# A four-layer kernel: state space tables without copies, statistics after the last ranking round, expert weights fetched later

### What does this kernel compute?

```python
# layer 1: top-32 cross attention -> FiLM, a diagonal state space filter, an FFN
scores = einsum('bthd,bghd->bhtg', Q, K) / sqrt(32)          # 4 heads
topv, topi = top_k(scores, 32); probs = softmax(topv)
c_t = einsum('btg,bgd->btd', scatter(probs, topi).mean(heads), V)
x = layernorm(x_text) * (1 + gate * scale_in) + gate * shift_in
powers = exp(dt * A * arange(L))                             # 256 channels x 64 states
K = 2 * einsum('dn,dnl->dl', C * (exp(dt * A) - 1) / A, powers).real
y = irfft(rfft(x) * rfft(K)) + x * D_skip
xt = x_text + y * (1 + gate * scale_out) + gate * shift_out
xt = layernorm(xt + gelu(layernorm(xt) @ W1 + b1) @ W2 + b2)
# layer 2: four fast feed-forward trees around one attention
# layer 3: 16-head cross attention, softmax over the keys, output projection
# layer 4: mixture of 8 experts, 4 per token, and a shared expert
```

### What does the change do?

It does four things in the first stage: the tables' first entries are set by GpSimd and their second entries are written where they are computed, without copies; the two halves of each G block are written by ScalarE from VectorE's product; the last multiplication of each half of the tables signals by itself; and the statistics of later batches stand behind the first half of the last ranking round. In the third layer SyncE waits for the gathered rows of two batches before it fetches the expert weights, and the maxima of two head groups share a tile, which is transposed once.

```diff
+                for t, one in ((zr, 1.0), (wr, 1.0), (zi, 0.0), (wi, 0.0)):
+                    pool.memset(t[:, 0, :], one).then_inc(g_blank, 1)
                 pool.memset(gr[:], 0.0).then_inc(g_blank, 1)
...
+                def blocks(n):
+                    act.wait_ge(g_blank, 6)
+                    act.wait_ge(g_made, n + 1)
+                    for h in range(2):
+                        q = slice(64 * h, 64 * h + 64)
+                        act.activation((gr, gi)[n][q, h], part[0][q, n * NCP:(n + 1) * NCP, :],
+                                       ACT.Copy).then_inc(g_set, 1)
...
                 act.wait_ge(core.loads[0], 16)
+                blocks(0)
                 x_normal(1)
+                blocks(1)
                 values_out(1)
...
-                    if ST <= i + 3 < B:
-                        x_stats(i + 3)
-                    if 0 <= i - 3 < NEXT - 1:
-                        next_stats(i - 3)
                     if has(b):
                         for r in (1, 2):
                             eight(b, r)
...
                         take(3, range(HALF))
+                    if ST <= i + 3 < B:
+                        x_stats(i + 3)
+                    if 0 <= i - 3 < NEXT - 1:
+                        next_stats(i - 3)
+                    if has(b):
                         shares_of(b)
...
                 def products():
                     wide = [P, NCP, HD]
-                    t0, t1 = (t[:, 0:NCP, :] for t in part)
...
+                    for n, (a, b, op) in enumerate(((cr, nci, ALU.add), (nci, cr, ALU.subtract))):
+                        t0, t1 = (t[:, n * NCP:(n + 1) * NCP, :] for t in part)
                         do.mark(dve.tensor_tensor(t0, zr[:], a, ALU.mult))
                         do.mark(dve.tensor_tensor(t1, zi[:], b, ALU.mult))
                         do.wait()
-                        for h in range(2):
-                            q = slice(64 * h, 64 * h + 64)
-                            do.mark(dve.tensor_tensor(out[q, h], t0[q], t1[q], op))
-                        do.wait()
-
-                for t in (zr, wr):
-                    do(dve.memset(t[:, 0, :], 1.0))
-                for t in (zi, wi):
-                    do(dve.memset(t[:, 0, :], 0.0))
-                do(dve.tensor_copy(cosb, zr[:, 1, :]))
-                do(dve.tensor_copy(sinb, zi[:, 1, :]))
-                z8 = powers(zr, zi, NCP, (cosb, sinb))
-                do(dve.tensor_copy(cosb, z8[0]))
-                do(dve.tensor_copy(sinb, z8[1]))
+                        dve.tensor_tensor(t0, t0, t1, op).then_inc(g_made, 1)
+
+                dve.wait_ge(g_blank, 4)
+                powers(zr, zi, NCP, after=(wr[:, 1, :], wi[:, 1, :]))
                 dve.wait_ge(core.loads[0], 16)
                 x_stats(1)
-                dve.wait_ge(g_blank, 2)
                 products()
+                dve.wait_ge(g_made, 2)
+                dve.wait_ge(g_set, 2)
...
+                dve.wait_ge(g_set, 4)
                 for n in range(2):
                     d = slice(n * HD // 2, (n + 1) * HD // 2)
                     extend(wr, wi, NA // 4, r8, i8, d)
-                    extend(wr, wi, NA // 2, r16, i16, d)
-                    dve.tensor_copy(sh, sq_).then_inc(tables, 1)
+                    extend(wr, wi, NA // 2, r16, i16, d, lambda ins: ins.then_inc(tables, 1))
+                    dve.wait_ge(tables, n + 1)
...
-        top = sb("max", [P, QC, ST, P])
+        top = sb("max", [P, HALVES, ST, P])
...
             def _(sp):
+                for b in range(2):
+                    sp.wait_ge(x_in[b], 16 * ST)
                 ahead.load(sp)
...
                     reached(dve, m_ps, b, n + 1)
-                    rows = qT[b % QK_SLOTS][:, 2 * n:2 * n + 2, :]
-                    dve.tensor_tensor(rows, (turns(b) if n else KEYS)[:], rows, ALU.add
-                                      ).then_inc(m_sb.s, 1)
+                    for c in (2 * n, 2 * n + 1):
+                        rows = qT[b % QK_SLOTS][:, c, :]
+                        last = dve.scalar_tensor_tensor(
+                            rows, (turns(b) if n else KEYS)[:, 0, :],
+                            own_rows[:, 1 - c % 2:2 - c % 2], rows, ALU.mult, ALU.add)
+                    last.then_inc(m_sb.s, 1)
...
-                    for c in range(2):
-                        for t in range(ST):
-                            last = pe.transpose((turns(b) if n else KEYS)[:, c, t * P:(t + 1) * P],
-                                                top[:, 2 * n + c, t, :], core.ident[:])
+                    for t in range(ST):
+                        last = pe.transpose((turns(b) if n else KEYS)[:, 0, t * P:(t + 1) * P],
+                                            top[:, n, t, :], core.ident[:])
```

More of the change, by code:

```diff
@@ L339, in first_stage @@
         chain, tables_built, picked = (core.sem("s4_" + n) for n in ("steps", "leaf_tables", "picks"))
-        asked, given, g_blank, khalf = (core.sem("s4_" + n) for n in (
-            "act_asked", "act_given", "G_blank", "K_half"))
+        asked, given, g_blank, khalf, g_made, g_set = (core.sem("s4_" + n) for n in (
+            "act_asked", "act_given", "G_blank", "K_half", "G_made", "G_blocks"))
         tables, kdone, kevac, fdone, spectrum_in = (core.sem("s4_" + n) for n in (
@@ L885, in exp, with cmul @@
                     do(dve.tensor_tensor(out, p, tint[:].bitcast(F32), ALU.mult))
-                def cmul(outr, outi, ar, ai, br, bi, t0, t1):
+                def cmul(outr, outi, ar, ai, br, bi, t0, t1, last=do):
                     do(dve.tensor_tensor(t0, ar, br, ALU.mult))
@@ L893, in cmul @@
                     do(dve.tensor_tensor(t1, ai, br, ALU.mult))
-                    do(dve.tensor_tensor(outi, t0, t1, ALU.add))
+                    last(dve.tensor_tensor(outi, t0, t1, ALU.add))
                 def csquare(outr, outi, ar, ai, t0, t1):
@@ L953, in _, with extend @@
                 do(dve.tensor_scalar(dci[:], dci[:], -1.0, None, ALU.mult))
-                def extend(tr, ti, have, br, bi, d=slice(0, HD)):
+                def extend(tr, ti, have, br, bi, d=slice(0, HD), last=do):
                     wide = [P, have, d.stop - d.start]
@@ L961, in extend, with powers @@
                          bi[:, d].unsqueeze(1).to_broadcast(wide),
-                         part[0][:, 0:have, d], part[1][:, 0:have, d])
-                def powers(tr, ti, count, base, square_last=True):
-                    br, bi = base
+                         part[0][:, 0:have, d], part[1][:, 0:have, d], last)
+                def powers(tr, ti, count, after=None):
+                    br, bi = tr[:, 1, :], ti[:, 1, :]
                     have, cur = 1, 0
                     while have < count:
[L969 to L974, removed]
+                        if have > 1:
                             extend(tr, ti, have, br, bi)
                         have *= 2
[L977 to L981, removed]
+                        if have == count and after is not None:
+                            out = after
+                        else:
+                            out = (sq[cur][:, 0, :], sq[cur][:, 1, :])
+                            cur = 1 - cur
+                        csquare(*out, br, bi, sh, sq_)
+                        br, bi = out
                     return br, bi, cur
@@ L985, in products @@
                     wide = [P, NCP, HD]
-                    t0, t1 = (t[:, 0:NCP, :] for t in part)
                     cr, nci = (t[:].unsqueeze(1).to_broadcast(wide) for t in (dcr, dci))
-                    for out, a, b, op in ((gr, cr, nci, ALU.add), (gi, nci, cr, ALU.subtract)):
+                    for n, (a, b, op) in enumerate(((cr, nci, ALU.add), (nci, cr, ALU.subtract))):
+                        t0, t1 = (t[:, n * NCP:(n + 1) * NCP, :] for t in part)
                         do.mark(dve.tensor_tensor(t0, zr[:], a, ALU.mult))
@@ L991, in products @@
                         do.wait()
-                        for h in range(2):
-                            q = slice(64 * h, 64 * h + 64)
-                            do.mark(dve.tensor_tensor(out[q, h], t0[q], t1[q], op))
-                        do.wait()
-                for t in (zr, wr):
-                    do(dve.memset(t[:, 0, :], 1.0))
-                for t in (zi, wi):
-                    do(dve.memset(t[:, 0, :], 0.0))
-                do(dve.tensor_copy(cosb, zr[:, 1, :]))
-                do(dve.tensor_copy(sinb, zi[:, 1, :]))
-                z8 = powers(zr, zi, NCP, (cosb, sinb))
-                do(dve.tensor_copy(cosb, z8[0]))
-                do(dve.tensor_copy(sinb, z8[1]))
+                        dve.tensor_tensor(t0, t0, t1, op).then_inc(g_made, 1)
+                dve.wait_ge(g_blank, 4)
+                powers(zr, zi, NCP, after=(wr[:, 1, :], wi[:, 1, :]))
                 dve.wait_ge(core.loads[0], 16)
                 x_stats(1)
-                dve.wait_ge(g_blank, 2)
                 products()
```

(8 more changed lines are left out.)

### What does the profiler show before the change?

The page is one execution under the profiler, slowest core; times in us unless marked ns, Lnnn a source line. Parts: engine busy times, 40 slices in busy tenths (PEclk is TensorE's granted clock), DMA queues, the critical chain, the costliest instruction groups (busy, mean ns, idle before and its releaser), DMA issues. The chain is left out here.

```text
span 1387.0 us, 24618 instructions
## 1 busy us (share of the span) xinstructions
PE 1183.4 (85%) x7104; PEld 862.8 (62%) x7108; DVE 887.7 (64%) x2537; ACT 581.6 (42%) x1106; POOL 475.9 (34%) x753
## 2 busy tenths in 40 slices
PE   1388799999987588899988949589999899999997
PEld 0286577877765467577767837456666555555564
DVE  7998989999932466666564547556766525353534
ACT  2115455666541223567763327246666521211120
POOL 2247444455555108837427237322120000000000
PEclk9658999999998899999998969779999999999999
DMA  9100000000000373496738516711010000000000
GB/s 260 37 2 1 1 1 1 1 1 1 1 1 1 77 252 99 143 288 218 253 100 267 158 46 107 200 36 17 9 16 2 1 0 1 15 0 15 0 16 15
DMA packets 92614, 92.25 MB, mean 67 GB/s; under 512 B 27080, under 2 KB 77770, under 8 KB 92492
## 3 DMA queue, kind: packets, MB, share of 16 engines
q1 hardware_dynamic: 80204, 65.59, 15.6%
q0 software_dynamic: 12288, 25.18, 7.1%
HBM read 76.05 MB, written 14.68 MB: 65 GB/s over the span
## 5 line engine op out<-in xcount | busy, mean ns | idle before, releaser
L3448 ACT ACTIVATE m_silu<-m_psG 128x512 f32<-128x512 f32 x48 | 28.7, 597 | 213.6 <-PE m_psU L3568 213.6
L3501 DVE TENSOR_TENSOR m_act<-m_silu,m_psU 128x512 f32<-128x512 f32 x48 | 33.0, 687 | 120.9 <-ACT m_silu L3448 105.7
L2212 PE MATMUL gq_psH<-gq_xT,gq_w 128*128 (+1 forms) x564 | 97.7, 297 | 5.5 <-issue 3.3
L2212 PEld LDWEIGHTS gq_psH<-gq_xT,gq_w 128*128 128x128 f32 x564 | 76.8, 196 | 31.9 <-issue 27.4
L2222 PE MATMUL gq_psY<-leaf_w,gq_hT 128*128 (+1 forms) x282 | 88.6, 396 | 5.7 <-DVE gq_hT L2098 5.5
L3568 PE MATMUL m_psG<-m_xnT,m_gate 128*128 128x512 f32 x192 | 90.6, 594 | 2.1 <-PEq L192 2.1
L3568 PE MATMUL m_psU<-m_xnT,m_up 128*128 128x512 f32 x192 | 90.2, 592 | 0.0
L2098 DVE SCALAR_TENSOR_TENSOR gq_hT<-gq_xT,unit_leaf,gq_act 128x128 f32<-128x128 f32 x141 | 49.7, 353 | 47.5 <-ACT gq_act L1930 27.2
L205 POOL TENSOR_SCALAR m_rstd<-m_mean_var 128x4 f32<-128x4 f32 x4 | 0.9, 232 | 229.7 <-DVE m_mean_var L1297 229.7
L1814 POOL DMA_INDIRECT gq_x<-rows_x,gq_token_i x48 | 46.2, 963 | 88.6 <-DVE gq_tile_row L2091 54.4
L765 DVE MATCH_REPLACE8 s_product_a_rest<-a_top,s_product_a_rest 128x256 f32<-128x256 f32 x192 | 76.1, 409 | 0.3 <-issue 0.3
(11 more groups left out here) (564 smaller groups left out, 3059.9 us busy)
## 6 DMA issues: line engine op xcount, KB each, us to landing
leaf_w<-in_group_w SPq DMA_DIRECT2D x128, 128.0 KB, 3.9
leaf_w<-in_group_w SPq DMA_DIRECT2D x64, 256.0 KB, 4.8
a_w<-in_L_xattn_W SPq DMA_DIRECT2D x2, 1024.0 KB, 12.5
rows_x<-token_rows SPq DMA_DIRECT2D x8, 256.0 KB, 4.6
sorted_y_q<-gq_y SPq DMA_DIRECT2D x16, 128.0 KB, 4.9
sorted_y_k<-rows_ahead SPq DMA_DIRECT2D x16, 128.0 KB, 5.2
sorted_y_v<-gq_y SPq DMA_DIRECT2D x16, 128.0 KB, 1.7
rows_f<-token_rows SPq DMA_DIRECT2D x8, 256.0 KB, 2.7
```

Of the source, the lines that this page charges most:

```text
L2212: last = pe.matmul(psH[n % 2][:, 0:P], w1[n % 3][:, c, :], xT[:, c, bass.ds(g * -P + u * P, P)], start=(c == 0), stop=(c == DC - 1))
```

### How long did it take before?

| What | Value |
|---|---|
| Median time | 1391.73 us |
| The profiled execution: its time, its span | 1388.73 us, 1387.0 us |
| Granted TensorE clock, mean | 0.93 |
| TensorE busy | 1183.4 us (85%) |
| VectorE busy | 887.7 us (64%) |
| ScalarE busy | 581.6 us (42%) |
| GpSimd busy | 475.9 us (34%) |

### Did it help?

New time over old: 1.0405, so slower.

The changed kernel takes 1446.99 us (median of 8 runs, 1443.11 to 1449.79) against 1390.02 us beside it: a ratio of 1.0405, 95% interval 1.0388 to 1.0422. It is about 57 us slower than the kernel before. The forecast was 1425 us.

What follows compares the result with a forecast made beforehand. It took VectorE as the limit of the first stage's turns and summed 1391.7 - 7 - 1.5 + 50 - 5 - 3 = 1425 us, range 1402 to 1438.

Steps and rivals of the forecast that it cites:

- the size of the stall: First stage, turns 0 to 4: L802 starts 10 us late in each, five times 10, so 50 us added.
- GpSimd's chain: First-stage turns: 4.3 us of factors and sum plus 7.9 us of products, so the product is ready at 276.8, not 263.0.
- The inverse transform: First-stage turns: TensorE, having stood idle, runs it at the low clock in 5.3 us.
- five equal turns: First stage: turns 0 to 4 each lose the same 10 us; turns 5 on have no later batch.
- that VectorE is the limit of the turns: First stage: VectorE starts each turn with L802 the moment the last one ends, without idle time.
- The 1.5 us expected from filling VectorE's wait for the exponents: Two late turns of the first stage: filling the 1.05 us wait for the exponents saves some 1.5 us.
- The savings: Whole kernel: the gains ahead of the first ranking, in late turns and in the second attention, 16.5 us in all.
- 7 us expected ahead of the first ranking: Ahead of the first turn: fewer products, memsets and copies, and statistics out of the first ranking, save near 7 us.
- The four half-height products: Ahead of the first turn: two 1,024-wide products replace them on VectorE, 5.0 us down to 2.5.
- The 5 us at the start of the second attention: Expert weights no longer stand beside the first gathers: 5 us back of the 12.1 us waited for them.
- The 3 us from the halved transposes: Second attention: halved transposes, less the dearer split additions, save about 3 us.
- The other outcome that the forecast named: First-stage turns: GpSimd's product has enough slack, nothing stalls, only savings stay, 1375 us; chance of faster 0.1.

### Why the forecast had the right sign and cause and too small a size

**The cause.** The forecast was 1425 us, at most 1438, and the kernel took 1447. It said that GpSimd runs in order, computes the factors of batch i+3 before it multiplies the spectrum of batch i, and so now starts that product too late for the next turn. The runs bear this out. With the statistics put back alone the changed kernel took 1377.4 us, with nothing but the statistics moved the old kernel took 1453.8, and with the statistics late but GpSimd's factors placed behind its product it took 1381.6, each against 1389.6. This is the main cause of the measured 57 us: VectorE's late statistics hold GpSimd's in-order program, that holds TensorE's inverse transform, and that holds VectorE's next turn, in each of the five turns of the pipeline, 0 to 4, that still have a later batch (38.8 us a turn before, 50.9 to 54.4 in turns 1 to 4).

**The step that failed** is the size of the stall, "five times 10, so 50 us". The trace has 67.1 us in these five turns, 13.4 a turn, and the old kernel with nothing but the statistics moved lost 64 us. Three terms of the sum were too small or missing:

- *GpSimd's chain*, taken as 12.2 us from rows in which the two engines did not collide. In the changed kernel it took 14.4 to 15.0 us in turns 0 to 3, 10.3 us more over the four, since its products now fall on VectorE's wide products and sum. One of GpSimd's products took up to 2.26 us instead of 1.27 and VectorE's sum 2.17 instead of 1.22. With the statistics moved behind those wide steps the chain was 12.0 us and the steps 1.23 us each. The Trainium skill ("SBUF — State Buffer", section "Who interferes with whom") states that a VectorE instruction with two inputs in SBUF contends with a GpSimd instruction that reads SBUF, and that one with at most one such input does not, outside the two-port modes. The trace agrees: beside VectorE's searches for eight maxima, which read one tensor, GpSimd's products kept their 1.27 us in the kernel before. They kept it too beside the replacement rounds, where an instruction of its own (MATCH_VALUE_LOAD in the trace) loads the eight values first.
- *The inverse transform*, taken as 5.3 us from one row, after an idle time of 5.7 us. In the changed kernel it took 6.05 to 6.5 us after idle times of 9.5 to 21 us, 4.8 us more over the five turns. In turn 2 the granted clock was 0.50 in its first 2.6 us (the level of 1.2 GHz); with other matmuls filling most of the wait, turn 2's transform took 3.72 us. The length of the idle time alone does not give the price: with GpSimd's factors behind its product it took 6.09 us after 3.33 us of idle time, and with the statistics moved further back 5.54 after 17.62. The forecast took a row from the low end of this spread. These other matmuls brought the kernel from 1447.0 to 1438.9 us. The Trainium skill ("TensorE: Matmul & The Clock Gate", section "What's actually happening") gives the same two levels, 1.2 GHz idle and 2.4 GHz busy.
- *Turn 4*. GpSimd there also computes the factors for the next layer's rows ahead of the product, from 351.36 to 356.43, 5.1 us; before, that hid in its idle time. The forecast counted five equal turns. The chain of this turn was 18.1 us, 5.9 more than the forecast's 12.2. The rows of the changed kernel:

```profile
351.36 0.22 POOL L205 TENSOR_SCALAR token_factor<-token_mean_var 128x2 f32<-128x2 f32 x1
...
356.43 2.25 POOL L508 TENSOR_TENSOR s_tables_a_work<-s_tables_a_work,a_xn 128x512 f32<-128x512 f32 x1
...
366.18 0.18 POOL L523 COPY s_tables_a_work<-s_tables_a_work 128x1 f32<-128x1 f32 x1
```

Against these 21 us stands a smaller error the other way: the chain starts 29.5 to 30.4 us into turns 1 to 4, where the forecast had 31.1, which gives 4.3 us back. That leaves 16.7 of the 17.1 us by which the stalls passed the forecast.

**A second step failed: that VectorE is the limit of the turns.** That VectorE starts a turn without waiting does not make it the limit. TensorE was busy 38.56 of 38.85 us of a turn at full clock, VectorE 35.91. The 1.5 us expected from filling VectorE's wait for the exponents did not come: with the statistics late and GpSimd's factors placed behind its product that wait fell from 1.05 to 0.27 us in turn 3, and the turn stayed 38.85 us. Late and early statistics, both without the stall, reach the last turn at 415.51 and 415.47 us. So TensorE is the limit of these turns as far as the rows show; no run took work off it.

**The savings**, forecast at 16.5 us in all, measured 12 with the statistics put back. Of 7 us expected ahead of the first ranking 5.5 were there at its start and 6.35 at its end (VectorE's last step of it began at 103.21 us instead of 109.56, with the statistics out of it). The four half-height products became two full ones as forecast (5.0 us down to 2.5); VectorE's chain as a whole began 0.6 us later in this trace. The 5 us at the start of the second attention were 4.0 (VectorE's waits for the gathers fell from 12.1 to 7.6 us, as the offset between the two traces, after less before, fell from 59.8 to 55.8 us).

The 3 us from the halved transposes are not there. The offset is 55.8 us at the first transposes of x and 56.1 at the last projection of that layer (1109.68 us before, 1165.80 after). Behind it stands 54.7 at the start of the last stage, but that is only where a low clock fell. Before, the last projection took 3.52 us at a granted clock of 0.55 and the first gate products of the last stage 1.98; after, the projection took 1.99 at 1.00 and the gate products 3.54 at 0.54. At the end the offset is 56.4 again.

With the statistics put back the kernel is 6.8 us ahead of the old one at the last turn (415.47 against 422.31 us), and the rest of its 12 us comes behind it.

**The other outcome that the forecast named**, 1375 us with no stall, needed slack in GpSimd's product. The rows held little: the product ended at 263.0 and TensorE began the transform at 267.9, 4.9 us, and GpSimd had 4.3 us of idle time ahead of its products, while the statistics moved back by 18 us.

**What stays open.** The savings and the cost measured apart (-12 and +64 us) add up to 52 by the medians, not 57; by the ratios (0.9923, 1.0477 and 1.0405) they are -10.7 and +66.3, 55.6 against 56.3, so the 5 us are not clear of the spread. The offset between the traces falls from 63.0 to 59.8 us across the second layer, which the change doesn't touch. That stretch, from the last turn's start to the second attention's first keys, took 461.1 us in the kernel before and 457.9 in the changed one, and between 457.3 and 461.1 in the kernels of the other runs, whose code is the same there. So no effect of the change can be read from it. The parts of the second attention's change were not run one by one.

### What carries over to other kernels?

Before a result is made later, read what the engine that consumes it does next in its own program: all work behind that wait moves too, and here putting two calls behind the product (factors after the spectrum) would have made the late result free. Price the new wait from where it will stand, not where it stood: here a wide two-input step of VectorE beside GpSimd's products cost both more than their rows had shown (2.17 us instead of 1.22, and 2.26 instead of 1.27). Take the price of a matrix engine that comes out of idleness from several rows, as one transform took 5.2 to 6.7 us here after idle times of 3 to 26 us. And an engine that never waits at a turn's start need not be the limit; look at every engine's busy time over exactly one turn.

### What did the runs show of the hardware?

VectorE's two-input steps and GpSimd's products stretched each other in pairs: 1.23 to about 1.95 (two in 3.88 us) and 2.17 us on VectorE, 1.27 to 2.26 us on GpSimd, while neither showed idle time; the loss is written as busy time. It need not fall on both: in turn 4 GpSimd's product took 2.25 us beside a sum of VectorE that had started 0.10 us before it and kept its 1.22. A 128x128 by 128x256 product in float32 written once in the program appeared twice in the trace, at about 0.22 us each (40 added matmuls took 80 records and 17.53 us in one turn, and a transform written as 8 products has 16 records), which made the first try at keeping TensorE busy twice as long as meant.
